# Moving jobs to other slots of a software pipeline, and normalising a second attention layer's rows before their transpose

## What was changed

Nearly all jobs get new slots. On VectorE the low halves of layer 1's exponentials (`E1_LO`) and of the heads (`HEADS_LO`) become jobs of their own, one slot after the transpose and early in VectorE's order. Layer 1's rows are scaled by the reciprocal of their sum and by the mask before the transpose (`norm1`), the sum being accumulated by the exponential; the ones beside the values, the sums in the product and `head1_out` on VectorE (two reciprocals and four products a batch) go. The values, and the head, are held twice (64 rows, as `wo1` is now), so that the two output products use different rows; both are issued in one slot, into banks c and d instead of a and c. The transposes of x use bank c instead of d, the heads' c and d in the other order.

```diff
@@ -20,25 +20,26 @@
 EPS = 1e-6
 NEG = 1e30
 
-FIRST, LAST = -45, (B - 1) * H + 42
-
-X_LOAD = (-45,)
-X_SQUARES = (-42, 1, NT)
-X_RSQRT = (-40,)
-X_NORM = (-39,)
-X_T = (-31, 1, 2)
-X_SPLIT = (-29,)
-QK_PRODUCT = (-25, 2, 4)
-QK_OUT = (-23, 2, 4)
-QK_MEAN = (-22, 2, 4)
-QK_NEWTON = (-21, 2, 4)
-K_GAIN = (-20, 4, 2)
-QK_SCALE = (-20, 2, 4)
-V_PRODUCT = (-17, 2, 2)
-V_OUT = (-15, 2, 2)
-HEADS = (-13, 1, NG)
-SPILL = (-13, 1, NG)
-STACK = (-12, 4, NG)
+FIRST, LAST = -46, (B - 1) * H + 44
+
+X_LOAD = (-46,)
+X_SQUARES = (-43, 1, NT)
+X_RSQRT = (-41,)
+X_NORM = (-40,)
+X_T = (-32, 1, 2)
+X_SPLIT = (-30,)
+QK_PRODUCT = (-26, 2, 4)
+QK_OUT = (-24, 2, 4)
+QK_MEAN = (-23, 2, 4)
+QK_NEWTON = (-22, 2, 4)
+K_GAIN = (-21, 4, 2)
+QK_SCALE = (-21, 2, 4)
+V_PRODUCT = (-18, 2, 2)
+V_OUT = (-15, 1, 2)
+HEADS = (-14, 1, NG)
+HEADS_LO = (-13, 1, NG)
+SPILL = (-12, 1, NG)
+STACK = (-11, 4, NG)
 MAX = (-8, 1, H)
 SHIFT = (-4, 4, NG)
 LOGITS = (0, 1, H)
@@ -46,28 +47,29 @@
 O_RECIP = (5, 4, NG)
 O_NORM = ((6, 4, 3), (17,))
 O_SPLIT = ((7, 4, 3), (18,))
-X1_LOAD = (17,)
-OUT_PRODUCT = (19, 2, 2)
-MASK_LOAD = (20,)
-X1_OUT = (21, 2, 2)
+X1_LOAD = (16,)
+OUT_PRODUCT = (18, 2, 2)
+MASK_LOAD = (19,)
+X1_OUT = (20, 2, 2)
 MASK_BIAS = (22,)
-PROJ1 = (24,)
-Q1 = (25,)
-K1_SPLIT = (26,)
-V1_T = (26,)
-V1 = (27,)
+PROJ1 = (23,)
+Q1 = (24,)
+K1_SPLIT = (25,)
+V1_T = (27,)
+V1 = (28,)
 SCORE1 = (27, 1, QT)
 EXP1 = (28, 1, QT)
-E1_T = (29, 1, QT)
-PV1 = (33,)
-SUMS1 = (34,)
-HEAD1 = (35, 1, 2)
-OUT1 = (38, 1, 2)
-X2_OUT = ((38,), (40,))
-STORE = (41,)
-
-MODULATION, FIRST_WEIGHTS, LAST_WEIGHTS = -32, -32, -29
-GAINS, ONES, DIAGONAL, WEIGHTS1, WOUT_HI, WOUT_LO, WO1, V1_ONES = -27, -27, -12, -11, -9, 1, (2, 3, 5, 7), 9
+NORM1 = (29, 1, QT)
+E1_T = (30, 1, QT)
+E1_LO = (31, 1, QT)
+PV1 = (38,)
+HEAD1 = (39,)
+OUT1 = (41,)
+X2_OUT = (42,)
+STORE = (43,)
+
+MODULATION, FIRST_WEIGHTS, LAST_WEIGHTS = -33, -33, -30
+GAINS, ONES, DIAGONAL, WEIGHTS1, WOUT_HI, WOUT_LO, WO1 = -27, -27, -12, -11, -9, 1, (2, 3, 5, 7)
 
 F32 = mybir.dt.float32
 F32R = mybir.dt.float32r
...
@@ -179,12 +181,12 @@
         pad_bias = sb("pad_bias", [P, S1])
         q1 = sb("q1", [96, S1], F32R)[:]
         k1 = sb("k1", [96, S1], F32R)[:]
-        head1_T = sb("head1_T", [2 * DK, S1])[:]
+        head1_T = sb("head1_T", [4 * DK, S1])[:]
         kv1 = sb("kv1", [64 + DK, S1])
-        sums1 = kv1[0:4 * DK]
-        v1 = sb("v1", [P, QT, P], F32R)
+        v1 = sb("v1", [P, QT, 4 * DK], F32R)
         e1 = [sb(f"e1_{q}", [P, S1]) for q in range(QT)]
         min1 = sb("min1", [P, QT])
+        sum1 = sb("sum1", [P, QT])
         e1_hi = sb("e1_hi", [P, QT, S1], F32R)
         e1_lo = sb("e1_lo", [P, QT, S1], F32R)
 
...
@@ -539,12 +541,15 @@
             def v1_hi(l):
                 act.wait_ge(p_vT, at(l, 1, 1))
                 wait(act, p_o1, at(l, 1, 0))
-                a.activation(v1[:, :, 0:DK], ps_d[:, 0:QT * DK].rearrange("p (t d) -> p t d", d=DK),
+                a.activation(v1[:, :, 0:DK], ps_d[:, 0:QT * DK].rearrange("p (t d) -> p t d", d=DK), ACT.Copy)
+                a.activation(v1[:, :, 2 * DK:3 * DK], ps_d[:, 0:QT * DK].rearrange("p (t d) -> p t d", d=DK),
                              ACT.Copy).then_inc(a_v1, 1)
 
             def exp1(l, q):
                 act.wait_ge(v_score1, at(l, 4, q + 1))
-                a.activation(e1[q][:], e1[q][:], ACT.Exp, scale=-1.0, bias=min1[:, q:q + 1]).then_inc(a_e1, 1)
+                wait(act, v_norm1, at(l, 4, 0))
+                a.activation(e1[q][:], e1[q][:], ACT.Exp, scale=-1.0, bias=min1[:, q:q + 1],
+                             accum_out=sum1[:, q:q + 1]).then_inc(a_e1, 1)
 
             def e1_hi_out(l, q):
                 act.wait_ge(p_eT, at(l, 4, q + 1))
@@ -552,10 +557,10 @@
                 a.activation(e1_hi[:, :, q * P:(q + 1) * P], ps_d[:].rearrange("p (t n) -> p t n", t=QT),
                              ACT.Copy).then_inc(a_e1hi, 1)
 
-            def sums1_out(l):
+            def head1_out(l):
                 act.wait_ge(p_o1, at(l, 1, 1))
-                act.wait_ge(v_k1lo, at(l, 1, 1))
-                a.activation(sums1, ps_c[0:4 * DK, :], ACT.Copy).then_inc(a_sums, 1)
+                wait(act, p_out1, at(l, 2, 0))
+                a.activation(head1_T, ps_c[0:4 * DK, :], ACT.Copy).then_inc(a_head1, 1)
 
             for s in range(FIRST, LAST):
                 if s == FIRST_WEIGHTS:
...
@@ -716,8 +714,11 @@
 
             def v1_lo(l):
                 dve.wait_ge(a_v1, at(l, 1, 1))
-                v.tensor_tensor(v1[:, :, DK:2 * DK], ps_d[:, 0:QT * DK].rearrange("p (t d) -> p t d", d=DK),
-                                f32(v1[:, :, 0:DK]), ALU.subtract).then_inc(v_v1, 1)
+                for k in (0, 2 * DK):
+                    ins = v.tensor_tensor(v1[:, :, k + DK:k + 2 * DK],
+                                          ps_d[:, 0:QT * DK].rearrange("p (t d) -> p t d", d=DK),
+                                          f32(v1[:, :, k:k + DK]), ALU.subtract)
+                ins.then_inc(v_v1, 1)
 
             def score1(l, q):
 
@@ -733,21 +734,17 @@
                 v.tensor_tensor(e1_lo[:, :, cols], ps_d[:].rearrange("p (t n) -> p t n", t=QT),
                                 f32(e1_hi[:, :, cols]), ALU.subtract).then_inc(v_e1lo, 1)
 
-            def head1_out(l, k):
-                cols = slice(k * N, (k + 1) * N)
-                dve.wait_ge(a_sums, at(l, 1, 1))
-                wait(dve, p_out1, at(l, 2, 0))
-                v.reciprocal(head1_T[:, cols], sums1[2 * DK:4 * DK, cols]).then_inc(v_head1, 1)
-                dve.wait_ge(v_head1, at(l, 6, 3 * k + 1))
-                v.tensor_tensor(head1_T[:, cols], head1_T[:, cols], sums1[0:2 * DK, cols],
-                                ALU.mult).then_inc(v_head1, 1)
-                dve.wait_ge(v_head1, at(l, 6, 3 * k + 2))
-                v.tensor_tensor(head1_T[:, cols], head1_T[:, cols], mask_bc[0:2 * DK, cols],
-                                ALU.mult).then_inc(v_head1, 1)
+            def norm1(l, q):
+
+                dve.wait_ge(a_e1, at(l, 4, q + 1))
+                v.reciprocal(sum1[:, q:q + 1], sum1[:, q:q + 1]).then_inc(v_recip1, 1)
+                dve.wait_ge(v_recip1, at(l, 4, q + 1))
+                v.tensor_scalar(e1[q][:], e1[q][:], sum1[:, q:q + 1], cond_T[:, l, q:q + 1],
+                                ALU.mult, ALU.mult).then_inc(v_norm1, 1)
 
             def x2_out(r, t):
                 dve.wait_ge(p_out1, at(r, 2, t + 1))
-                v.tensor_tensor(x1[r % 2][:, t], (ps_a, ps_c)[t][:], x1[r % 2][:, t], ALU.add).then_inc(v_x2, 1)
+                v.tensor_tensor(x1[r % 2][:, t], (ps_c, ps_d)[t][:], x1[r % 2][:, t], ALU.add).then_inc(v_x2, 1)
 
             for s in range(FIRST, LAST):
                 if s == MODULATION:
@@ -758,6 +755,12 @@
                     row_max(b, h)
                 for b, g in due(s, *SHIFT):
                     shift_out(b, g)
+                for l, q in due(s, *E1_LO):
+                    e1_lo_out(l, q)
+                for f, g in due(s, *HEADS_LO):
+                    heads_lo(f, g)
+                for l, q in due(s, *NORM1):
+                    norm1(l, q)
                 for b, g in due_parts(s, O_NORM):
                     o_norm(b, g)
                 for l, _k in due(s, *Q1):
@@ -773,22 +776,15 @@
                     score1(l, q)
                 for l, t in due(s, *X1_OUT):
                     x1_out(l, t)
-                for f, g in due(s, *HEADS):
-                    heads_lo(f, g)
                 for f, j in due(s, *QK_SCALE):
                     qk_scale(f, j)
-                for l, k in due(s, *HEAD1):
-                    head1_out(l, k)
-                for l, q in due(s, *E1_T):
-                    e1_lo_out(l, q)
-                for r, t in due_parts(s, X2_OUT):
-                    x2_out(r, t)
+                for r, _k in due(s, *X2_OUT):
+                    for t in range(NT):
+                        x2_out(r, t)
                 if s == WOUT_LO:
                     wout_lo_part()
                 if s in WO1:
                     wo1_part(WO1.index(s))
-                if s == V1_ONES:
-                    v1_ones()
 
         @block.tensor
         def _(pe):
...
@@ -943,29 +939,32 @@
 
             def e1_transposes(l, q):
                 ps = use("d", v_e1lo, at(l, 4, q + 1))
-                pe.wait_ge(a_e1, at(l, 4, q + 1))
+                pe.wait_ge(v_norm1, at(l, 4, q + 1))
                 for t in range(QT):
                     ins = tr(ps[:, t * P:(t + 1) * P], e1[q][:, t * P:(t + 1) * P], ident)
                 ins.then_inc(p_eT, 1)
 
             def weighted_v1(l):
 
-                use("c", a_sums, at(l, 1, 1))
+                use("c", a_head1, at(l, 1, 1))
                 pe.wait_ge(v_v1, at(l, 1, 1))
-                if l == 0:
-                    pe.wait_ge(s_ones1, 1)
                 pe.wait_ge(v_e1lo, at(l, 4, 4))
                 for t in range(QT):
```

(58 more changed lines are left out.)

## What the kernel has to compute

```python
# layer 0
xn = _rms_norm(x, g_norm) * (1.0 + scale) + shift
qkv = xn @ W_qkv                       # 16 heads of 32
q = _rms_norm(q, g_q); k = _rms_norm(k, g_k)
attn = _softmax(einsum('bhqd,bhkd->bhqk', q, k) * d ** (-0.5))
o = einsum('bhqk,bhkd->bhqd', attn, v)
x = x + o + o @ W_out
# layer 1: xt is x transposed, 512 x 256
q = xt @ Wq[1]; k = xt @ Wk[1]; v = xt @ Wv[1]          # 512 x 16
scores = einsum('bqd,bkd->bqk', q, k) * sqrt_dk_inv
scores = scores * hmask + (1.0 - hmask) * -1e+30
attn = softmax(scores, axis=2) * vmask
heads = tile(attn @ v, (1, 1, 16))
x = x + transpose(heads @ Wo, (0, 2, 1))
```

## The kernel as it stood

| | us |
|---|---|
| time, median of 3 (lowest, highest) | 569.1 (568.87, 569.96) |
| the profiled execution's own time | 566.93 |
| its span | 565.1 |
| TensorE busy | 460.1 (81%) |
| VectorE busy | 333.2 (59%) |
| ScalarE busy | 283.5 (50%) |
| GpSimd busy | 151.3 (27%) |
| mean granted clock of TensorE | 0.912 of full |

### Profiler output for the unedited kernel

The page is one execution under the profiler, slowest core; times in us unless marked ns, Lnnn a source line. Parts: engine busy times, 40 slices in busy tenths (PEclk is TensorE's granted clock), DMA queues, the critical chain, the costliest instruction groups (busy, mean ns, idle before and its releaser), DMA issues.

```text
span 565.1 us, 8788 instructions
## 1 busy us (share of the span) xinstructions
PE 460.1 (81%) x2877; PEld 326.9 (58%) x2877; DVE 333.2 (59%) x577; ACT 283.5 (50%) x606; POOL 151.3 (27%) x315
## 2 busy tenths in 40 slices
PE   5495986999889978898989888988897678778562
PEld 1284874777668656775768466855675346445240
DVE  0643478575475937683667466665767456554524
ACT  2456355475576447653665277536643452462230
POOL 2386342434132313323332322311311000101000
PEclk9689789999899999999899999999998779958856
DMA  7906456267324462338223722463246323200100
GB/s 301 252 12 188 117 142 207 68 144 229 86 58 129 133 187 56 95 124 230 58 49 122 217 67 61 124 186 94 58 133 186 94 56 95 87 8 0 57 0 37
DMA packets 39252, 64.25 MB, mean 114 GB/s; under 512 B 5140, under 2 KB 22304, under 8 KB 39208
## 3 DMA queue, kind: packets, MB, share of 16 engines
q1 hardware_dynamic: 39208, 63.69, 40.1%
HBM read 42.57 MB, written 20.97 MB: 112 GB/s over the span
## 4 chain that ended last, share of the span: by engine, by line
PE 54%; DVE 15%; ACT 8%; DMA 8%; issue 8%; SPq 5%; DVEq 0%; ACTq 0%
PE ps_a L833 12%; PE ps_o L917 11%; PE ps_b L833 8%; DMA qk_stack<-heads_dram 7%; DVE head_T L740 4%; PE ps_max L889 4%; PE ps_logit L903 3%; PE ps_d L948 3%; SPq L276 3%; PE ps_d L927 3%; PE ps_c L942 2%; DVE e_lo L733 2%; PE ps_c L959 2%; DVE maxima L675 2%; PE ps_d L841 1%
## 5 line engine op out<-in xcount | busy, mean ns | idle before, releaser
L508 ACT ACTIVATE e<-ps_logit 128x512 f32<-128x512 f32 x128 | 76.1, 595 | 147.1 <-PE ps_logit L903 146.7
L675 DVE TENSOR_REDUCE maxima<-ps_max 128x2 f32<-128x512 f32 x128 | 87.8, 687 | 88.7 <-PE ps_max L889 88.3
L889 PE MATMUL ps_max<-qk_stack 96*128 96x256 f32 x256 | 55.3, 298 | 20.2 <-DMA qk_stack<-heads_dram 19.8
L889 PEld LDWEIGHTS ps_max<-qk_stack 96*128 96x128 f32 x256 | 49.0, 198 | 34.9 <-issue 15.2
L903 PE MATMUL ps_logit<-qk_stack 97*128 97x256 f32 x256 | 58.0, 310 | 2.1 <-ACT e L508 2.1
L403 POOL TENSOR_TENSOR o_lo<-o_n,o_hi 128x256 fp32r<-128x256 f32 x32 | 23.5, 736 | 124.2 <-ACT o_hi L522 124.2
L833 PE MATMUL ps_a<-wqkv_hi,xn_hi 128*128 128x512 f32 x96 | 43.3, 451 | 5.1 <-issue 4.8
L392 POOL TENSOR_TENSOR head_t<-head_y 128x16 f32<-128x16 f32 x32 | 10.7, 336 | 128.5 <-ACT head_y L492 128.4
L903 PEld LDWEIGHTS ps_logit<-qk_stack 97*128 97x128 f32 x256 | 42.4, 202 | 4.6 <-ACT e L508 3.1
L733 DVE TENSOR_TENSOR e_lo<-ps_d,e_hi 128x512 fp32r<-128x512 f32 x32 | 22.1, 690 | 38.2 <-ACT e_hi L552 38.1
L833 PE MATMUL ps_b<-wqkv_hi,xn_hi 128*128 128x512 f32 x96 | 41.5, 433 | 0.0
(11 more groups left out here) (139 smaller groups left out, 992.4 us busy)
## 6 DMA issues: line engine op xcount, KB each, us to landing
heads_dram<-heads_T SPq DMA_DIRECT2D x32, 512.0 KB, 4.4
qk_stack<-heads_dram SPq DMA_DIRECT2D x128, 128.0 KB, 3.9
qk_stack<-heads_dram SPq DMA_DIRECT2D x32, 256.0 KB, 3.6
x_in<-in_x_dram SPq DMA_DIRECT2D x8, 512.0 KB, 3.3
x<-in_x_dram SPq DMA_DIRECT2D x8, 512.0 KB, 5.0
out_dram<-x SPq DMA_DIRECT2D x8, 512.0 KB, 4.3
w_qkv_in<-in_L_cond_W_qkv_dram SPq DMA_DIRECT2D x4, 768.0 KB, 11.1
w_emb_in<-in_L_cond_W_emb_dram SPq DMA_DIRECT2D x4, 512.0 KB, 6.6
```

What stands on the lines that cost most here:

```text
L508: a.activation(e[h % (2 * G)][:].rearrange("p t n -> p (t n)"), ps_logit[:], ACT.Exp).then_inc(a_e, 1)
L675: v.tensor_reduce(maxima[:, h // G, :, h % G], ps_max[h % 2][:].rearrange("p (t n) -> p t n", t=NT), AX.X, ALU.max).then_inc(v_max, 1)
L889: ins = mm(ps_max[h % 2][:, t * N:(t + 1) * N], q_stack[0:SHIFT_ROW, h, t * P:(t + 1) * P], k_stack[0:SHIFT_ROW, h, :], start=True, stop=True)
```

## Timing with the edit

Faster: a run takes 4.2% less time than it did.

The kernel after takes 546.18 us, the median of five executions (542.58 to 548.04), against 569.1 us before. The ratio is 0.958, with a 95% interval of 0.955 to 0.962. The profiled execution after is the fastest of its five (542.58 us, span 540.5); the one before was also at the low end of its kernel (566.93 us, span 565.1). So the traces differ by 24.6 us of span where the medians differ by 22.9.

A forecast was written before the change was run, and what follows sets the result against it. The kernel was taken as close to TensorE, with some 7 us of a batch in waits between engines. The sum was 569.1 - 14 (middle) - 9.3 (tail), about 546 us; the forecast was 547 us, 80% between 537 and 560.

The forecast's parts named there:

- The main cause: VectorE's layer 1 head work, 43.1 us in pieces up to 1.7 us, delays the heads' low halves and stacking; the change removes it.
- The way from the head work to the stack: On VectorE, head work stands among the heads' low halves, whose stacking TensorE awaits: 9.6 us of waits over six batches.
- The cost of the new scaling: On VectorE, 32 added row scalings, at most 0.69 us each, a column's reciprocal about 0.1: estimated 25 us in small pieces.
- The wait for the queries' low half: TensorE's 12.8 us wait over six batches; more slots before its reader; with the stack wait 22.4 us, 3.7 a batch.
- Two us a batch, or 14 us over seven batches: In mid-run, 2 of the 3.7 us a batch of query and stack waits come back net; seven batches give 14 us.
- The batch: In mid-run a batch takes 62 us with TensorE busy for 54.5; some 7 us are waits between engines.
- Two scores transposes a batch still waiting about 1 us: On TensorE, the scores' low half now follows a row maximum of the next slot, leaving two waits of about 1 us.
- The tail: At the end, 10.8 us of head work leave the chain and a scaling of about 1.5 us enters: 9.3 us less.
- The way to the other side: Heads' spill follows SyncE's shift rows; late stacking and scaling hop add 2 us a batch: 574 us; chance of slower 0.07.

## Looking back

### Why the prediction was right, and where its steps were not

- **The main cause: VectorE's head work of layer 1 is gone.** The prediction said that 43.1 us of it, in pieces of up to 1.7 us, made the stacked heads late and stood twice in the tail. This held: it was the head work. With the new normalising put alone into the old slots, the kernel took 550.7 us against 568.9, 18.3 of the 22.9 us. TensorE's wait for the stacked heads fell from 14.8 to 6.2 us in the middle of the run, its 4.1 us of waits for layer 0's residual sum (which stands behind the head work on VectorE) went, and the tail fell from 78.7 to 71.9. With the new slots alone, and the head work kept, it took 560.4 us.
- **The way from the head work to the stack.** The prediction had the head work standing among the heads' low halves. It does stand there, but it held them up little: in a mid-run batch of the kernel before the low half began 0.2 us after ScalarE's high half was done. What it held up was SyncE's load of the mask, which had to wait for the last product of the head work, and behind which the spill of the heads stands in SyncE's order. The spill went out at 251.34 us, though its data were ready at 248.20; with the new normalising alone it went out 0.02 us after they were ready. The kernel with the new slots and the head work kept also has no such wait, and its stack wait fell as much, to 5.8 us. So the 8.6 us of this wait were not shown to need either the shorter work or the new slots, and may come from that one wait on SyncE.
- **The cost of the new scaling.** It was estimated at 25 us, from a product of the same shape and about 0.1 us for a column's reciprocal, which no row had; it measured 17.5 + 4.8 = 22.3 us (547 and 151 ns each).
- **The wait for the queries' low half.** The prediction counted its 12.8 us with the stack wait as 3.7 us a batch, of which 2 would come back. The wait did vanish, but as a price it failed. With the values' transpose alone moved a slot later in the old kernel, the waits for queries, keys and exponentials went from 17.6 to 20.8 us in the middle, and the kernel took 582.1 us. With the new normalising alone the full 12.8 us stayed and most of the gain came. In the old slots it was a stretch of a chain that the scores wait for anyhow. The kernel after also has the projection, the queries and the keys a slot earlier, and what that is worth was not measured by itself.
- **Two us a batch, or 14 us over seven batches.** The middle gave 16.9 us, the start took 3.5: 13.4. That this is so near 14 is luck, as the terms are others. Five batches in mid-run gave 3.4 us each, 17.1 in all, where 2 had been said, and the rest of the middle gave nothing. The start, which the prediction put at nothing, cost 3.5 us. Two more loads of output weights in front of the second batch's x cost it: with them taken out (and the output products on shared rows) the first transpose of maxima came at 65.0 us instead of 69.8, and the time fell by 4.0 us.
- **The batch.** It was read as 62 us, of which TensorE is busy for 54.5; that window is longer than a batch, which takes 59.1 us with 51.5 busy. The 7 us and more of waits that the argument needs are there all the same, 7.6.
- **Two scores transposes a batch still waiting about 1 us.** There are two a batch, but of 1.6 us each: 19.5 us in 12 waits, more than the 15.8 before. This is the largest wait left.
- **The tail.** Predicted 9.3 us, measured 11.2. The new normalising alone gives 6.8 of it, less than the 10 us or so of head work that leave the chain; the new slots alone cost 5.3 there, and the rest came only with both.
- **The way to the other side.** Spilling one slot closer to the maxima was to make the stack late. The stack wait fell in both kernels with the new slots (6.2 us, and 5.8 with the head work kept), so this never came near.
- **What the prediction left out: the clock.** While the head work stands on VectorE, moving jobs about it can lose more than the waits show. With the values' transpose a slot later, and with only the low halves of the heads and scores a slot later, the old kernel took 582.1 and 590.6 us. In the second TensorE's idle time in the middle grew by 4.9 us, its busy time by 15.6, at a granted clock of 0.92 instead of 0.96; in the profile of the first, by 5.6 and 17.1, also at 0.92. The kernel after has 0.96 in its middle, as before, so this plays no part in its gain; it does say why a part of such a change may be a loss by itself. What made the clock fall in these two kernels is not shown.

That the two output products run side by side on their own rows fits what the Trainium skill says of small products (TensorE: Matmul & The Clock Gate, Part 3, "The mechanism"): tiles in different row groups overlap, with starts about 4 ns apart. The trace agrees, with both starting at 210.69 us, but with the rows shared again the middle of the run took 403.3 us against 403.0. The 4.3 us of TensorE's busy time that the side by side run saves there (360.0 against 364.3) are off the path.

What stays open: how much of the middle's gain would come from letting the mask's load go without waiting for the head work, and nothing else; how much of the 4.6 us that the slots add on top of the new normalising belongs to which move; and why the granted clock fell when single jobs were moved in the old kernel.

### What to carry to other kernels

In a pipeline of slots, look for long instructions on an engine that has idle time: what waits for their end is the cost, and not the busy time. Look for it on other engines too: here a queue of transfers that goes in order stood still for one load that waited for such work, with the transfer that mattered behind it. A wait that the profile puts down to one reader is only worth its length if what the engine does next isn't waiting for the same chain; follow it to the next reader before counting it. And count what a change loads at the start: a load issued ahead of the second batch's input delays the whole pipeline once.

### What the runs showed of the hardware

- A reciprocal of 32x256 float32 took VectorE 1741 ns, the product with the mask of the same shape 412: 4.2 times as long. The Trainium skill (VectorE: DVE Perf Modes, "First, the fixed hardware budget") has the reciprocal as an iterative divide with a repeat count of 8, which fits that it is slow; the ratio of whole instructions is what the trace has. Of one column (128x1) it took 151 ns.
- The length of a single wait doesn't tell what TensorE's clock will do. In the kernel before it waited 2.03 and then 0.61 us between 208 and 214 us, and the window from 200.8 to 215.8 us still had the full clock (1.00, 2.4 GHz). With only the low halves of heads and scores put a slot later in that kernel it waited 1.28 us at 261.3, and from 264.8 us on the products ran at the 1.2 GHz level (0.63 us where 0.39 had been). The busy time that this kernel lost over the middle of its run, 15.6 us, was three times the growth of the waits, 4.9 us.
- Scaling 128x512 float32 by two columns (547 ns) was shorter on VectorE than a difference of the same shape with one operand from PSUM (680 ns).
